# A block's attention scores with k's rows as weights and q on a block diagonal

## What was changed

The score matmuls take rows of `k_stack` as weights, one block of 128 keys for four heads at once, and q from a block diagonal (`q_diag`) as the moving side, so that a unit is one matmul. q is spread by four more transfers, `k_stack` has three buffers, and the shift transfer goes into two partitions of `q_diag` for four heads at once. The units cover other quarters of the score matrix, and the causal selections and `weigh` follow. VectorE normalises the rows of a later sequence in slot 6 rather than 7, ahead of the routing operations of slot 7. ScalarE evicts the heads at the start of its slot. To make room, several tiles are laid over others, the load of `gates` is moved behind the steps, and GpSimd clears more tiles at the start.

```diff
-NORMALISE_NEXT_AT = 7
+NORMALISE_NEXT_AT = 6
...
     (stack_k)
-                        s.wait(sp, S["k_spread"], 0, SPREAD, SPREAD)
+                        s.wait(sp, S["score_mm"], -2, UNITS, UNITS)
...
     (stack_q_high)
-                        s.wait(sp, S["score_mm"], -1, UNITS, UNITS)
+                        s.wait(sp, S["max_mm"], -1, UNITS, UNITS)
+                        s.wait(sp, S["q_spread"], -1, SPREAD, SPREAD)
...
-                        sp.dma_start(shift_rows_of(q), zero_row[:].bitcast(F32).rearrange("p (o t) -> p o t", o=1).broadcast_to([8, GROUPS, T])
-                                     ).then_inc(S["stacked"], 16)
...
+                def spread_q():
+
+                    if s.has(1):
+                        s.wait(sp, S["stacked"], 1, STACKED, STACKED)
+                        s.wait(sp, S["score_mm"], -1, UNITS, UNITS)
+                        if s.t == -1:
+                            sp.wait_ge(S["zeroed"], 18)
+                        if s.t == 0:
+                            sp.wait_ge(S["zeroed"], 26)
+                        for w in range(4):
+                            at = slice(ROWS * w, ROWS * (w + 1))
+                            sp.dma_start(q_diag[(s.t + 1) % 2][at, :, w, :].bitcast(F32), q_stack[(s.t + 1) % 2][at].bitcast(F32)
+                                         ).then_inc(S["q_spread"], 16)
...
     (GpSimd, clear_rest and clear_second)
+                nc.gpsimd.memset(k_stacks[:, 1:3].bitcast(F32), 0.0).then_inc(S["zeroed"], 1)
+                for g in range(GROUPS):
+                    nc.gpsimd.memset(q_diags[:, 0, g].bitcast(F32), 0.0).then_inc(S["zeroed"], 1)
...
+                    nc.gpsimd.memset(q_diags[:, 1, g].bitcast(F32), 0.0).then_inc(S["zeroed"], 1)
...
     (keep_causal)
-                        s.wait(pool, S["exp_done"], d, UNITS, 3 * g + 2 + m)
+                        s.wait(pool, S["exp_done"], d, UNITS, 3 * g + 1 + m)
...
     (shift_out)
-                    act_e.dma_start(shift_rows_of(q_stack[(s.t + d) % 2])[:, g, :], shift_t[g % 2][:].bitcast(F32)).then_inc(shift_in[g % 2], 16)
+                    s.wait(act_e, S["q_spread"], d, SPREAD, SPREAD)
+                    act_e.dma_start(shift_rows_of(q_diag[(s.t + d) % 2])[0:2, g], shift_t[g % 2][:].bitcast(F32)).then_inc(shift_in[g % 2], 16)
...
     (ScalarE, each slot)
                 for n in range(UNITS):
+                    if n in HEADS_OUT_AT and s.has(HEADS_OUT_AT[n][1]):
+                        heads_out(*HEADS_OUT_AT[n])
...
                         exp(u, d)
-                    if n in HEADS_OUT_AT and s.has(HEADS_OUT_AT[n][1]):
-                        heads_out(*HEADS_OUT_AT[n])
...
     (scores)
-                    if c < 2:
-                        for n in range(2):
-                            last = nc.tensor.matmul(bank[:, n * T:(n + 1) * T], ks[:, g, 2 * c + n, 0:P], q[:, g, :],
-                                                    start=True, stop=True)
-                    else:
-                        for w in range(4):
-                            last = nc.tensor.matmul(bank[:, w * P:(w + 1) * P], ks[:, g, w, P:T], q[:, g, P:T],
-                                                    start=True, stop=True)
+                    keys, late = ((0, 0), (1, 1), (0, 1))[c]
+                    last = nc.tensor.matmul(ps_sc[u % 2][:].rearrange("p (w q) -> p w q", w=4),
+                                            k_stack[(s.t + d) % 3][:, g, keys * P:(keys + 1) * P],
+                                            q_diag[(s.t + d) % 2][:, g, :, late * P:(late + 1) * P], start=True, stop=True)
```

More of the change, by code:

```diff
@@ L172, in exp_unit @@
     return ((n - LAG) % UNITS, -1 if n < LAG else 0)
-STACKED = 16 * 4
+STACKED = 16 * 3
 SPREAD = 16 * 4
@@ L275, in block_program @@
         k_diag = [k_diags[:, n] for n in range(2)]
-        k_stack = sb("k_stack", [P, GROUPS, T], F32R)
-        zero_row = sb("zero_row", [8, T], F32R)
+        k_stacks = sb("k_stacks", [P, 3, GROUPS, T], F32R)
+        k_stack = [k_stacks[:, n] for n in range(3)]
+        with nc.sbuf_tensor("q_diags", [P, 2, GROUPS, 4, T], F32R) as q_diags:
+            pass
+        after_e = sb("after_e", [P, 2 * GROUPS * 4 * T])
+        q_diag = [q_diags[:, n] for n in range(2)]
         maxima = sb("maxima", [P, TILES, HEADS])
@@ L317, in block_program @@
         taken = sb("taken", [1, EXPERTS])
-        over = sb("over", [1, EXPERTS, GROUP_TILES[0]])
+        over = rope_t[0:1, 0, 0:EXPERTS * GROUP_TILES[0]].rearrange("p (e n) -> p e n", e=EXPERTS)
         tiles_of = sb("tiles_of", [1, EXPERTS])
@@ L323, in block_program @@
         jumps = sb("jumps", [1, 2, EXPERTS + 1])
-        reached = sb("reached", [1, ROW_TILES[0], EXPERTS + 1])
-        jumped = sb("jumped", [1, ROW_TILES[0], EXPERTS + 1])
+        reached, jumped = [t[0:1, 0:ROW_TILES[0] * (EXPERTS + 1)].rearrange("p (n e) -> p n e", n=ROW_TILES[0])
+                           for t in (turned_a, turned_b)]
         reached_n = sb("reached_n", [1, ROW_TILES[0]])
@@ L329, in block_program @@
         tile_at = sb("tile_at", [1, ALL_ROW_TILES], I32)
-        row_in_all = sb("row_in", [P, RING, ROW])
+        row_in_all = after_e[:, 0:RING * ROW].rearrange("p (n r) -> p n r", n=RING)
+        gates = after_e[:, RING * ROW:RING * ROW + B * D].rearrange("p (b d) -> p b d", b=B)
         row_in = [row_in_all[:, n] for n in range(RING)]
@@ L340, in block_program @@
         gate_sign, gate_neg, gate_size = [over_of(x1, 6 * D)[0:B, n * 2 * D:(n + 1) * 2 * D] for n in range(3)]
+        bo_s = over_of(x1, 12 * D)[:, 11 * D:12 * D]
+        causal_s = over_of(x1, 14 * D)[:, 12 * D:14 * D].rearrange("p (n k) -> p n k", n=2)
+        gate_row = over_of(x1, 12 * D)[0:B, 6 * D:11 * D]
         wmod_s = over_of(heads_t, 6 * D)
@@ L459, in _ @@
             sp.dma_start(x_in[1][:], x_v[1]).then_inc(x_loaded[1], 16)
-            sp.dma_start(causal_s[:], causal).then_inc(S["loaded_m"], 16)
-            for dst, src in ((wo_s[:], wo), (bo_s[:], bo.broadcast_to([P, D])), (router_s[:], router)):
+            sp.dma_start(causal_s, causal).then_inc(S["loaded_m"], 16)
+            for dst, src in ((wo_s[:], wo), (bo_s, bo.broadcast_to([P, D])), (router_s[:], router)):
                 sp.dma_start(dst, src).then_inc(S["loaded_o"], 16)
@@ L479, in emit @@
                     sp.wait_ge(S["zeroed"], 3)
-                    sp.dma_start(shift_rows_of(k_stack), rows[:].rearrange("p n r -> p (n r)")[0:8, 0:GROUPS * T].rearrange(
+                    sp.dma_start(shift_rows_of(k_stack[0]), rows[:].rearrange("p n r -> p (n r)")[0:8, 0:GROUPS * T].rearrange(
                         "p (g t) -> p g t", g=GROUPS)).then_inc(S["ones_in"], 16)
@@ L500, in stack_k @@
                         s.wait(sp, S["low_done"], 1, 2, 1)
-                        s.wait(sp, S["k_spread"], 0, SPREAD, SPREAD)
+                        s.wait(sp, S["score_mm"], -2, UNITS, UNITS)
+                        if s.t == 0:
+                            sp.wait_ge(S["zeroed"], 14)
                         for n, part in enumerate((high, low, high)):
-                            sp.dma_start(way(k_stack, n), part[:, 1, :].bitcast(F32)).then_inc(S["k_stacked"], 16)
+                            sp.dma_start(way(k_stack[(s.t + 1) % 3], n), part[:, 1, :].bitcast(F32)).then_inc(S["k_stacked"], 16)
                 def stack_q_high():
@@ L509, in stack_q_high @@
                         if s.t == -1:
-                            sp.wait_ge(S["zeroed"], 5)
-                        s.wait(sp, S["score_mm"], -1, UNITS, UNITS)
-                        q = q_stack[(s.t + 1) % 2]
+                            sp.wait_ge(S["zeroed"], 4)
+                        s.wait(sp, S["max_mm"], -1, UNITS, UNITS)
+                        s.wait(sp, S["q_spread"], -1, SPREAD, SPREAD)
                         for n in range(2):
-                            sp.dma_start(way(q, n), high[:, 0, :].bitcast(F32)).then_inc(S["stacked"], 16)
-                        sp.dma_start(shift_rows_of(q), zero_row[:].bitcast(F32).rearrange("p (o t) -> p o t", o=1).broadcast_to([8, GROUPS, T])
-                                     ).then_inc(S["stacked"], 16)
+                            sp.dma_start(way(q_stack[(s.t + 1) % 2], n), high[:, 0, :].bitcast(F32)).then_inc(S["stacked"], 16)
                 def stack_q_low():
@@ L527, in spread_k @@
                         s.wait(sp, S["k_stacked"], 1, 48, 48)
+                        s.wait(sp, S["max_mm"], -1, UNITS, UNITS)
                         if s.t == -1:
                             sp.wait_ge(S["ones_in"], 16)
-                            sp.wait_ge(S["zeroed"], 9)
+                            sp.wait_ge(S["zeroed"], 8)
                         if s.t == 0:
-                            sp.wait_ge(S["zeroed"], 18)
+                            sp.wait_ge(S["ones_in"], 48)
+                            sp.wait_ge(S["zeroed"], 22)
                         for w in range(4):
```

(63 more changed lines are left out.)

26 lines of the change are left out of this document (7 added, 19 removed).

## The computation

```python
mod = (silu(c) @ wmod).reshape(16, 6, 1, -1)          # sa, ca, ga, sb, cb, gb; ga and gb kept away from 0
h = layernorm(x) * (1 + ca) + sa                      # x: 16 x 256 x 128
q, k, v = heads(h @ WQ.T + bq), heads(h @ WK.T + bk), heads(h @ WV.T + bv)   # 16 heads of 8
q, k = rope(q), rope(k)
p = softmax(causal(q @ k.T / sqrt(8)))                # 16 sequences x 16 heads x 256 x 256
x = x + ga * ((p @ v) @ Wo.T + bo)
h = layernorm(x) * (1 + cb) + sb
w = top2(softmax(h @ router.T)), made to sum to 1     # 8 experts
x = x + gb * sum_over_e(w[e] * (gelu(h @ w_fc[e] + b_fc[e]) @ w_proj[e] + b_proj[e]))
```

## Baseline

| | us |
|---|---|
| time, median of 3 runs (584.28 to 586.44) | 586.28 |
| the profiled execution's own time | 582.33 |
| its span in the profile | 580.5 |
| TensorE (PE) busy | 474.6 (82%) |
| VectorE (DVE) busy | 401.2 (69%) |
| ScalarE (ACT) busy | 306.9 (53%) |
| GpSimd (POOL) busy | 344.6 (59%) |

### One profiled run, no edit

How to read it: one execution, slowest core, us unless ns; L and a number is a source line. 1 busy time by engine, 2 the same in 40 slices (tenths; PEclk the granted TensorE clock), 3 DMA queues, 4 the chain that set the end, 5 groups by cost and what they waited for, 6 DMA issues and landing times.

```text
span 580.5 us, 13494 instructions
## 1 busy us (share of the span) xinstructions
PE 474.6 (82%) x3982; PEld 382.3 (66%) x3982; DVE 401.2 (69%) x1200; ACT 306.9 (53%) x878; POOL 344.6 (59%) x476
## 2 busy tenths in 40 slices
PE   2478889779779797887887887887999999999950
PEld 1346566556557565565565565566899999999940
DVE  6676788797896888888888969752455554446642
ACT  1014555445554544554554545554678788788740
POOL 5514354455863963873873864762487677556762
PEclk9879999999997999999999999986999999999995
DMA  5223522723623435435336354311123233235622
GB/s 143 75 64 103 139 79 71 208 79 106 188 79 107 135 109 140 119 110 155 105 107 165 86 113 128 90 34 48 47 73 80 77 102 98 73 89 168 193 55 99
DMA packets 71894, 61.53 MB, mean 106 GB/s; under 512 B 10329, under 2 KB 65245, under 8 KB 71824
## 3 DMA queue, kind: packets, MB, share of 16 engines
q1 hardware_dynamic: 65712, 51.15, 32.2%
q0 software_dynamic: 4544, 8.47, 4.4%
q10 hardware_dynamic: 1568, 1.05, 0.7%
HBM read 26.45 MB, written 13.04 MB: 68 GB/s over the span
## 4 chain that ended last, share of the span: by engine, by line
PE 58%; DVE 18%; issue 8%; ACT 4%; DMA 4%; POOL 3%; SPq 2%; ACTq 1%; DVEq 0%; POOLq 0%
PE ps_sc L1424 10%; PE ps_pv L1544 6%; PE ps_max L1432 6%; PE ps_pv L1432 5%; PE misc L1588 5%; DVE maxima L1246 4%; DVE z L939 3%; PE ps_sc L1517 3%; PE misc L1559 3%; PE misc L1526 2%; DVE low L1204 2%; PE ps_max L1492 2%; PE ps_max L1485 2%; PE ps_max L1487 2%; PE misc L1580 2%
## 5 line engine op out<-in xcount | busy, mean ns | idle before, releaser
L841 ACT ACTIVATE probs<-ps_sc 128x512 f32<-128x512 f32 x192 | 114.9, 599 | 118.7 <-PE ps_sc L1517 66.7
L1246 DVE TENSOR_REDUCE maxima<-ps_max 128x2 f32<-128x512 f32 (+1 forms) x192 | 131.3, 684 | 57.3 <-PE ps_max L1494 39.7
L708 POOL TENSOR_SCALAR_AFFINE_SELECT probs<-probs 128x512 f32<-128x512 f32 x128 | 81.9, 640 | 76.2 <-ACT probs L841 75.0
L695 POOL DMA_INDIRECT results<-after_k,row_in x78 | 77.8, 997 | 54.0 <-DVE after_k L1020 38.1
L805 ACT ACTIVATE after_k<-ps_sc,after_k 128x128 f32<-128x128 f32 x312 | 98.4, 374 | 0.3 <-PE ps_sc L1424 0.3
L1424 PE MATMUL ps_sc<-x_in,after_k 128*128 128x128 f32 x624 | 84.8, 280 | 2.5 <-DVE after_k L1013 2.2
L1424 PEld LDWEIGHTS ps_sc<-x_in,after_k 128*128 128x128 f32 x624 | 77.5, 195 | 3.3 <-issue 2.4
L655 POOL DMA_INDIRECT sorted_rows<-rows,slots x64 | 64.6, 1010 | 14.5 <-issue 7.5
L1513 PE MATMUL ps_sc<-q_stacks,k_diags 128*128 128x256 f32 x256 | 62.9, 328 | 1.3 <-DMA q_stacks<-shift_t 1.3
L1492 PE MATMUL ps_max<-k_diags,q_stacks 128*128 128x512 f32 x128 | 62.1, 485 | 1.7 <-DVE maxima L1246 1.7
L1013 DVE COPY after_k<-wfc_s 128x644 f32 x78 | 40.6, 520 | 30.2 <-issue 30.0
(11 more groups left out here) (157 smaller groups left out, 930.5 us busy)
## 6 DMA issues: line engine op xcount, KB each, us to landing
k_diags<-k_stack SPq DMA_DIRECT2D x64, 128.0 KB
gate_now<-gate_rows SPq DMA_DIRECT2D x16, 320.0 KB, 4.2
row_in<-sorted_rows SPq DMA_DIRECT2D x78, 65.0 KB, 1.8
k_stack<-high SPq DMA_DIRECT2D x32, 128.0 KB, 2.1
q_stacks<-high SPq DMA_DIRECT2D x32, 128.0 KB
x_in<-in_x SPq DMA_DIRECT2D x16, 128.0 KB, 3.0
k_stack<-low SPq DMA_DIRECT2D x16, 128.0 KB, 2.1
q_stacks<-low SPq DMA_DIRECT2D x16, 128.0 KB
```

What stands on the lines that cost most here:

```text
L695: nc.gpsimd.indirect_dma_start(result_dram, bass.IndirectOffsetOnAxis(ap=row_in[m % RING][:, D + 1:D + 2].bitcast(U32), axis=0), y_out[m % ...
L708: nc.gpsimd.affine_select(four, four, [[0, 4], [1, P]], ALU.is_ge, 0.0, base=0, channel_multiplier=-1).then_inc(S["causal_done"], 1)
L841: nc.scalar.activation(probs[:, g % 2, c], ps_sc[u % 2][:], ACT.Exp, scale=SCALE).then_inc(S["exp_done"], 1)
L1246: nc.vector.tensor_reduce(to, of, AX, ALU.max).then_inc(S["max_done"], 1)
```

## On the chip

New time over old: 0.9581, so faster.

The kernel after takes 560.60 us (559.59 to 561.96, 4 runs) against 585.28 us in the same job; the ratio is 0.9581, with a 95% interval of 0.9544 to 0.9618. It is 24.7 us faster. The profiled execution took 559.59 us.

What follows compares the result with a forecast made beforehand. The prediction took VectorE, busy 49.54 of 58 us, as the floor under a mostly TensorE chain. Gains of 0.5 + 0.6 + 0.5 = 1.6 us per step, cut to 1.3, times 15 steps gave 20 us: 567 us, range 554 to 580.

Steps and rivals of the forecast that it cites:

- 1.3 us per step: Attention steps: the summed gain of at most 1.6 us, less some lost to VectorE's floor, over 15 full steps: 20 us.
- The step of 21.87 us: Attention pipeline: the length of a step from one transpose of z to the next, 220.06 to 241.93 us.
- z earlier is worth perhaps 0.6 us per step: TensorE's 1.8 us wait per step for z: normalising in slot 6 saves perhaps 0.6 us per step.
- The score units save 0.17 us in each of 64 groups, about 11 us, part of it hidden: TensorE's scores: the four-matmul unit becomes one, 0.40 to 0.23 us; about 11 us in all, part hidden behind VectorE waits.
- The heads' wait of 0.86 us per step falls by 0.5 or more: TensorE's wait for the heads: evicting them first on ScalarE removes most of 0.86 us, 0.5 us or more per step.
- The start costs 1 to 2 us: Kernel start: extra clearing on GpSimd and the first sequence's four spread transfers cost 1 to 2 us.
- The spreads of q have half a step of slack; if not, 603 us: Later spread transfers have slack; otherwise delayed shifts cost 2.5 us per step, 37 us in all, about 603 us; slower 0.09.

## Review

### Why the prediction was right, and where its reasons were not

The forecast was 567 us with a range of 554 to 580, from about 20 us of gain at 1.3 us per step; 560.6 us was measured, 24.7 us less than before, at 1.52 us per step.

**The main cause.** VectorE and TensorE wait for one another in every step, and the change takes waits out of that loop: VectorE's wait for TensorE fell from 32.7 to 15.0 us in 240 us of the steady state, and a step from 22.55 to 21.03 us (the mean of ten, from the sixth to the sixteenth eviction of h, which comes once per sequence). Normalising z one slot earlier and evicting the heads first give 1.08 us of those 1.52 by themselves (with only these two, the kernel took 574.22 us against 583.97). The new score units give the rest, and only on that condition: alone, without the two changes of order, they made the kernel 7.9 us slower (591.88 us). Over the whole launch the changes of order alone are 9.8 of the 24.7 us; 7.5 us of the gain lie before and after the ten steps that were measured, and there the changes of order alone gave nothing in sum.

**The sum.** That the total came out near the forecast is in part luck. The terms were z 0.6, the heads 0.5 and the score units 0.5 us per step, cut to 1.3 for VectorE's share. With the old score units, z and the heads together gave the 1.1 us that was put for them (1.08), and the score units 0.44 on top. But the terms do not add: the score units alone made a step 1.11 us longer (23.66 us against 22.55). And the 7.5 us outside the ten steps stood in the forecast as a cost of 1 to 2 us. The step of 21.87 us that the forecast started from is the shorter of two kinds that alternate; ten steps averaged 22.55 us.

**"z earlier is worth perhaps 0.6 us per step."** The mechanism was right, but the size hangs on the score units. With the new ones, putting the normalisation back into slot 7 made the kernel after 22.4 us slower (582.97 us), 1.98 us per step. Two things add up. The lateness itself is 0.87 us per step. The other 1.11 us are TensorE's clock. In the steps that route (every second one, in which VectorE also searches for the top experts), TensorE waits 3.2 us for z where it had waited 2.4 in the kernel before. Against the start of z it does not come to the wait sooner (2.15 us ahead, 2.19 before); z is ready later, because its two normalisations take 1.43 us and not 0.59 beside a causal selection and an addition of GpSimd, which came there with the new score units. Behind the wait the granted clock falls to 0.50 (1.2 GHz) for up to 9 us, so that a score unit takes 0.43 us and not 0.23. Ten matmuls that nothing reads, put into that wait, brought the clock from 0.93 to 1.00 from 120 to 360 us and the time from 582.97 to 572.03 us. That the clock is what costs is shown by this; that GpSimd's moved work is what makes the wait longer is read from the traces, and no run tried it alone. The prediction had no term for the clock, nor for GpSimd. The Trainium skill, in "TensorE: Matmul & The Clock Gate", section "HAM oscillation — how this bites in real kernels", tells of a kernel whose matmuls start at the half clock after each wait for a transfer; the trace here agrees, with VectorE's z in the transfer's place and a granted clock of 0.50.

**"The score units save 0.17 us in each of 64 groups, about 11 us, part of it hidden."** One matmul over 512 columns did add the 0.23 us that was put for it, down from 0.39 for four. But nearly all was hidden: with the units cut again into as many matmuls as before, and all else as after, the kernel took 563.99 us, 3.4 us more and hardly clear of noise, and a step grew by 0.14 us, not 0.64, while TensorE's waits shrank from 33.8 to 28.7 us in 240 us. What the score units give beyond that, about 0.3 us per step, stays open.

**"The heads' wait of 0.86 us per step falls by 0.5 or more."** Right: the wait is gone, and with the eviction put back behind the exponential a step was 0.55 us longer and the kernel 11.2 us slower. In the profiled executions 5.5 us of that are in ten steps of the steady state, 2.4 us before them, and 3.9 us behind them, with the stretch where attention gives way to the experts; there the granted clock was 0.66 and 0.54 in two windows of 15 us against 0.89 in both.

**"The start costs 1 to 2 us."** No such loss shows in the sum: the sixth eviction of h came at 104.61 us, 3.4 us earlier than before. TensorE did wait 5.7 us for the first stack of q, 2.0 before, but an early wait of 8.3 us for z had shrunk to 4.1. The start of single executions is too uneven for more: with only the score units cut into more matmuls, the third eviction came at 47.82 us, against 44.60 after and 46.16 before.

**"The spreads of q have half a step of slack; if not, 603 us."** The slack was not there on ScalarE, which sends the shifts: it waited ten times for the spreads in the 240 us of the steady state, 7.6 us in all and up to 0.8 us at a time. But this never reached TensorE, whose waits there hold none for the transfer of a spread or a shift, and the loss of 2.5 us per step did not come, although the DMA share rose from 0.44 to 0.57.

**The transition.** Some 4 us of the gain come after the steps, 242.9 us from the sixteenth eviction of h to the end against 247.0 before. There the granted clock falls for a time in every kernel profiled, for different lengths. The stretch took 240.6 to 244.3 us in the four kernels that have both the new score units and the early eviction of the heads, and 246.8 to 248.0 in the four that lack one of the two, in one execution of each. So neither alone seems to bring it; why both together do was not tried.

### What to carry to other kernels

Where two engines feed each other, count a change by which engine ends the wait: 0.64 us less work on TensorE per step was worth 0.14 us, and two normalisations moved ahead of other work on VectorE were worth 1.98 us, 1.11 of it through the clock. A change of one engine's units moves the work of the others too: here GpSimd's selections came to run beside the operation that TensorE waited for, the wait grew from 2.4 to 3.2 us, and the clock fell behind it. Look in both traces at the longest wait, at what runs beside the operation that ends it, and at the granted clock behind it, and shorten that wait in the same change.

### What was not expected of the hardware

A VectorE normalisation beside GpSimd's elementwise operations and selections takes about twice as long. In the kernel before, the normalisation of z in slot 7 took 333 ns for 128x128; in slot 6 after, 601 ns on average. The two groups, of before and of after (busy us, mean ns, idle before):

```profile
L939 DVE TENSOR_SCALAR z<-x_in,moments,rstd 128x128 f32<-128x128 f32 x20 | 5.9, 333 | 0.0
```

```profile
L973 DVE TENSOR_SCALAR z<-x_in,moments,rstd 128x128 f32<-128x128 f32 x20 | 11.2, 601 | 0.0
```

In the timeline after, GpSimd's addition and selection overlap it:

```profile
205.77 0.75 POOL L787 TENSOR_TENSOR rows<-rows,gate_now 128x256 f32<-128x256 f32 x1
205.90 1.29 DVE L973 TENSOR_SCALAR z<-x_in,moments,rstd 128x128 f32<-128x128 f32 x2
206.48 0.63 POOL L739 TENSOR_SCALAR_AFFINE_SELECT probs<-probs 128x512 f32<-128x512 f32 x1
```

So two normalisations take 0.96 to 1.29 us where they took 0.59: the earlier slot gives back 0.4 to 0.7 us per step of VectorE's time, in steps in which VectorE is the busiest engine. The later slot does not escape it once the score units are new: with z normalised in slot 7 there, two normalisations took 1.42 to 1.43 us in each of the five steps that route, where 0.33 us each had been expected, and 0.59 us in the five that do not. In the five traces that were compared (before, after, and with the new score units alone, with the changes of order alone and with only z put back), all 30 pairs of normalisations that ran beside such work took 0.96 to 1.43 us, and all 20 that overlapped it by less than 0.1 us took 0.58 or 0.59 us; a transfer that GpSimd issued beside them made no difference. VectorE's maxima, read from PSUM, stayed at 683 ns against 684. The Trainium skill, in "SBUF — State Buffer", section "Who interferes with whom", says that VectorE shares its second pair of SBUF ports with GpSimd, that `tensor_scalar` can be held up there and `tensor_reduce` never on this chip; the trace agrees with both, as far as these durations go.
